# q and k kept at 192 columns and turned in two pieces each, q written twice with zeros

### What does this kernel compute?

```python
h = x @ qkv_w.T + qkv_b                    # x: layer norm of the embedding, C = 192
q, k, v = split into 12 heads of 16
q = rms_norm(q, q_norm_w); k = rms_norm(k, k_norm_w)    # over the 16 values of a head
w = softmax(einsum('bhnd,bhmd->bhnm', q, k) / sqrt(16))
out = einsum('bhnm,bhmd->bhnd', w, v) @ proj_w.T + proj_b
```

### What was edited?

`qk_rows` keeps q and k without padding, so each is turned in two pieces of 96 columns. A piece holds six heads, two in each field of 32 rows: an even and an odd one. k's turned pieces are copied as they are. q's are written twice, with a scale per row that is zero in the rows of the odd heads, and then one that is zero in those of the even heads, so that a matmul over 32 rows gives the scores of one head. The order of the heads within the score banks changes with it, and two memsets at the start go.

```diff
@@ -27,6 +27,7 @@
 HD = D // HEADS
 GROUPS = 3
 CHUNKS = HEADS // GROUPS
+KCUTS = CHUNKS // 2
 HPAD = 32
 NE = 16
 CAP = 64
...
@@ -105,13 +106,14 @@
         xT_pair = arena(4 * P)
         xT = [xT_pair[:, u * 2 * P:(u + 1) * 2 * P] for u in range(2)]
         squares = [arena(2 * HEADS * (HD + 1)).rearrange("p (h d) -> p h d", d=HD + 1) for _ in range(2)]
-        qk_pad = [arena(2 * HEADS * HPAD) for _ in range(2)]
-        turned = arena(4 * CHUNKS * P)
-        kT, qT = ([turned[:, (2 * k + u) * CHUNKS * P:(2 * k + u + 1) * CHUNKS * P] for u in range(2)] for k in range(2))
+        qk_rows = [arena(2 * D) for _ in range(2)]
+        turned = arena(2 * (CHUNKS + KCUTS) * P)
+        qT = [turned[:, u * CHUNKS * P:(u + 1) * CHUNKS * P] for u in range(2)]
+        kT = [turned[:, (2 * CHUNKS + u * KCUTS) * P:(2 * CHUNKS + (u + 1) * KCUTS) * P] for u in range(2)]
         terms_0 = turned[:, 0:8 * D].rearrange("p (k u d) -> p k u d", k=4, u=2)
         words = [arena(2 * D).rearrange("p (u d) -> p u d", u=2) for _ in range(2)]
         terms_2, terms_3 = (arena(8 * D).rearrange("p (k u d) -> p k u d", k=4, u=2) for _ in range(2))
-        arena(WCOL_SPARE - 20 * D - 2 * 2 * HEADS)
+        arena(2 * D * 2 + 2 * KCUTS * P + WCOL_SPARE - 20 * D - 2 * 2 * HEADS)
 
         v_pair = arena(2 * HEADS * HPAD)
         v_aug = [v_pair[:, u * HEADS * HPAD:(u + 1) * HEADS * HPAD] for u in range(2)]
...
@@ -164,8 +166,8 @@
         pair_table = shared[0:MODAL_V * SEG_V, 0:2 * D]
         rawid = shared[:, 2 * D:2 * D + 5 * NSEQ].bitcast(I32).rearrange("p (k n) -> p k n", k=5)
         wrapped = shared[:, 2 * D + 5 * NSEQ:2 * D + 10 * NSEQ].rearrange("p (k n) -> p k n", k=5)
-        qk_norm = sb("qk_norm", [GW, 2])
-        qk_scale = sb("qk_scale", [GW, 1])
+        qk_norm = sb("qk_norm", [GW, 3])
+        qk_scale = sb("qk_scale", [GW, 2])
         mhalf = sb("mhalf", [P, 2, 2])
         expert_iota = sb("expert_iota", [P, NE])
         token_iota = sb("token_iota", [P, NSEQ])
...
@@ -603,14 +605,16 @@
             def kT_in(i, u):
                 act.wait_ge(sem(f"p_kT{u}"), i + 1)
                 freed(act, sem(f"p_sT{u}"), i)
-                S.copy(kT[u][0:GW, :], (psum_t, psum_q[1])[u][0:GW, :]).then_inc(sem(f"kT{u}"), 1)
+                S.copy(kT[u][0:GW, :], (psum_t, psum_q[1])[u][0:GW, 0:KCUTS * P]).then_inc(sem(f"kT{u}"), 1)
 
             def qT_in(i, u):
                 act.wait_ge(sem(f"p_qT{u}"), i + 1)
                 freed(act, sem(f"p_sT{u}"), i)
                 if i == 0:
                     act.wait_ge(sem("qk_scale"), 1)
-                S.activation(qT[u][0:GW, :], (psum_q[0], psum_t)[u][0:GW, :], ACT.Copy, scale=qk_scale[0:GW, 0:1]).then_inc(sem(f"qT{u}"), 1)
+                for odd in range(2):
+                    S.activation(qT[u][0:GW, odd * KCUTS * P:(odd + 1) * KCUTS * P], (psum_q[0], psum_t)[u][0:GW, 0:KCUTS * P],
+                                 ACT.Copy, scale=qk_scale[0:GW, odd:odd + 1]).then_inc(sem(f"qT{u}"), 1)
 
             def guard_in(i, u):
                 act.wait_ge(sem(f"p_guardT{u}"), i + 1)
...
@@ -839,8 +843,6 @@
 
             def blanks():
                 for u in range(2):
-                    V.memset(qk_pad[u], 0.0).then_inc(sem("ones"), 1)
-                for u in range(2):
                     V.memset(guard16[u][:, :], 0.0).then_inc(sem("ones"), 1)
                 for u in range(2):
                     V.memset(squares[u][:, :, HD:HD + 1], RMS_EPS * HD).then_inc(sem("ones"), 1)
...
@@ -869,7 +871,7 @@
 
             def scale_in():
                 dve.wait_ge(sem("const"), 16 * N_CONST)
-                V.scalar_tensor_tensor(qk_scale[:, :], qk_norm[:, 0:1], HD ** 0.5 / ROOT_GAIN ** 2, qk_norm[:, 1:2], ALU.mult, ALU.mult).then_inc(sem("qk_scale"), 1)
+                V.scalar_tensor_tensor(qk_scale[:, :], qk_norm[:, 0:2], HD ** 0.5 / ROOT_GAIN ** 2, qk_norm[:, 2:3].broadcast_to([GW, 2]), ALU.mult, ALU.mult).then_inc(sem("qk_scale"), 1)
 
             def variance(i, src, stats_at, mv_at, tag):
 
...
@@ -947,7 +949,7 @@
                 dve.wait_ge(sem(f"sq{u}"), i + 1)
                 freed(dve, sem(f"p_kT{u}"), i)
                 freed(dve, sem(f"p_qT{u}"), i)
-                V.tensor_tensor(qk_pad[u].rearrange("p (h d) -> p h d", d=HPAD)[:, :, 0:HD],
+                V.tensor_tensor(qk_rows[u].rearrange("p (h d) -> p h d", d=HD),
                                 psum_q[u][:, 0:2 * D].rearrange("p (h d) -> p h d", d=HD),
                                 rs_qk[:, u, :].unsqueeze(2).broadcast_to([P, 2 * HEADS, HD]), ALU.mult).then_inc(sem(f"qk{u}"), 1)
 
...
@@ -1277,12 +1279,15 @@
                 T.matmul(dst, xt[0:HALF, 0:P], w[0:HALF, 0, start:start + width], start=True, stop=False)
                 return T.matmul(dst, xt[0:k1, P:2 * P], w[0:k1, 1, start:start + width], start=False, stop=True)
 
-            def k_pad(u):
-                return qk_pad[u][:, HEADS * HPAD:]
+            by_tile = [2 * GROUPS * k + 2 * g + odd for odd in range(2) for k in range(KCUTS) for g in range(GROUPS)]
+
+            def tile_of(h):
+
+                return h % (2 * GROUPS) // 2, h // (2 * GROUPS), h % 2
 
             def tx(i):
                 pe.wait_ge(sem("xn"), 2 * i + 2)
-                freed(pe, sem("qT1"), i)
+                freed(pe, sem("qT1"), 2 * i)
                 for u in range(2):
                     T.transpose(psum_t[0:HALF, u * 2 * P:u * 2 * P + P], xn[u][:, 0:HALF], ident[:, :])
                     last = T.transpose(psum_t[0:HALF, u * 2 * P + P:(u + 1) * 2 * P], xn[u][:, HALF:D], ident[:, :])
...
@@ -1305,33 +1310,34 @@
                 pe.wait_ge(sem(f"qk{u}"), i + 1)
                 if u == 0:
                     pe.wait_ge(sem("v"), i + 1)
-                for c in range(CHUNKS):
-                    last = T.transpose((psum_t, psum_q[1])[u][0:GW, c * P:(c + 1) * P], k_pad(u)[:, c * GW:(c + 1) * GW], ident[:, :])
+                for c in range(KCUTS):
+                    last = T.transpose((psum_t, psum_q[1])[u][0:GW, c * P:(c + 1) * P], qk_rows[u][:, D + c * GW:D + (c + 1) * GW], ident[:, :])
                 last.then_inc(sem(f"p_kT{u}"), 1)
 
             def tq(i, u):
                 pe.wait_ge(sem(f"qk{u}"), i + 1)
                 if u == 1:
                     pe.wait_ge(sem("kT0"), i + 1)
-                for c in range(CHUNKS):
-                    last = T.transpose((psum_q[0], psum_t)[u][0:GW, c * P:(c + 1) * P], qk_pad[u][:, c * GW:(c + 1) * GW], ident[:, :])
+                for c in range(KCUTS):
+                    last = T.transpose((psum_q[0], psum_t)[u][0:GW, c * P:(c + 1) * P], qk_rows[u][:, c * GW:(c + 1) * GW], ident[:, :])
                 last.then_inc(sem(f"p_qT{u}"), 1)
 
             def gs(i, u):
 
                 pe.wait_ge(sem(f"kT{u}"), i + 1)
-                pe.wait_ge(sem(f"qT{u}"), i + 1)
+                pe.wait_ge(sem(f"qT{u}"), 2 * i + 2)
                 if i == 0:
                     pe.wait_ge(sem("linear"), NPAIR - 1)
                 if u == 0:
                     freed(pe, sem("probs1"), i)
                 else:
                     pe.wait_ge(sem("probs0"), i + 1)
-                for h in range(HEADS):
-                    c, g = divmod(h, GROUPS)
+                for h in by_tile:
+                    g, k, odd = tile_of(h)
+                    c = odd * KCUTS + k
                     rows_ = slice(g * HPAD, (g + 1) * HPAD)
                     last = T.matmul(psum_s[:, g, c * P:(c + 1) * P], qT[u][rows_, c * P:(c + 1) * P],
-                                    kT[u][rows_, c * P:(c + 1) * P], start=True, stop=True)
+                                    kT[u][rows_, k * P:(k + 1) * P], start=True, stop=True)
                 last.then_inc(sem(f"p_guard{u}"), 1)
 
             def tg(i, u):
...
@@ -1341,10 +1347,11 @@
             def sT(i, u):
 
                 pe.wait_ge(sem(f"guard{u}"), i + 1)
-                for h in range(HEADS):
-                    c, g = divmod(h, GROUPS)
+                for h in by_tile:
+                    g, k, odd = tile_of(h)
+                    c = odd * KCUTS + k
                     rows_ = slice(g * HPAD, (g + 1) * HPAD)
-                    T.matmul(psum_s[:, g, c * P:(c + 1) * P], kT[u][rows_, c * P:(c + 1) * P],
+                    T.matmul(psum_s[:, g, c * P:(c + 1) * P], kT[u][rows_, k * P:(k + 1) * P],
                              qT[u][rows_, c * P:(c + 1) * P], start=c == 0, stop=False)
 
             def sub(i, u):
...
@@ -1369,7 +1376,8 @@
                             pe.wait_ge(sem("rank"), RANK_STEPS * b + 5)
                 for h in range(HEADS):
                     c, g = divmod(h, P // HPAD)
-                    cut = (h % GROUPS * CHUNKS + h // GROUPS) * P
+                    tile, k, odd = tile_of(h)
+                    cut = (tile * CHUNKS + odd * KCUTS + k) * P
                     last = T.matmul(psum_m[u][g * HPAD:(g + 1) * HPAD, c * P:(c + 1) * P], v_aug[u][:, h * HPAD:(h + 1) * HPAD],
```

(11 more changed lines are left out.)

### What does the profiler show before the change?

How to read it: one execution, slowest core, us unless ns; L and a number is a source line. 1 busy time by engine, 2 the same in 40 slices (tenths; PEclk the granted TensorE clock), 3 DMA queues, 4 the chain that set the end, 5 groups by cost and what they waited for, 6 DMA issues and landing times.

```text
span 364.7 us, 10053 instructions
## 1 busy us (share of the span) xinstructions
PE 317.1 (87%) x3788; PEld 200.4 (55%) x3802; DVE 273.7 (75%) x758; ACT 195.1 (54%) x328; POOL 183.6 (50%) x179
## 2 busy tenths in 40 slices
PE   8997898799899999889999870786799999999970
PEld 3533666666667777667777640343355655555540
DVE  7676996854879889997757768663788898898940
ACT  2534654533466666646665621253577777787740
POOL 5778580787368671017200154733247667666421
PEclk9996999965999999999999996799699999999996
DMA  3436930224716965190606076179011221222100
GB/s 76 120 96 170 284 106 16 68 47 66 203 30 139 267 120 135 57 253 21 185 15 189 11 216 172 32 213 264 14 54 41 56 67 46 60 56 65 47 11 0
DMA packets 34496, 37.26 MB, mean 102 GB/s; under 512 B 5783, under 2 KB 32189, under 8 KB 34446
## 3 DMA queue, kind: packets, MB, share of 16 engines
q1 hardware_dynamic: 25680, 24.20, 23.3%
q0 software_dynamic: 8192, 11.84, 14.6%
q10 hardware_dynamic: 576, 0.59, 0.5%
HBM read 30.18 MB, written 6.82 MB: 101 GB/s over the span
## 4 chain that ended last, share of the span: by engine, by line
PE 41%; DVE 30%; issue 9%; POOL 5%; DVEq 5%; DMA 3%; SPq 2%; ACT 1%; POOLq 0%
PE psum L1543 7%; PE psum L1277 6%; DVE shared L1220 6%; PE psum L1278 5%; PE psum L1521 4%; DVEq L1224 4%; PE psum L1347 4%; PE psum L1333 3%; PE psum L1526 2%; POOL shared L406 2%; DMA weights<-in_wo 2%; POOL weights L406 2%; DVE small L877 2%; PE psum L1414 2%; PE psum L1533 2%
## 5 line engine op out<-in xcount | busy, mean ns | idle before, releaser
L1220 DVE COPY shared<-weights 128x1152 f32 x120 | 86.0, 772 | 24.9 <-issue 11.4
L749 ACT COPY shared<-weights 128x1152 f32 x40 | 46.1, 1154 | 14.5 <-DVE blk_col L1211 9.1
L537 POOL DMA_INDIRECT tower_out<-shared,oidx x20 | 26.4, 1319 | 44.1 <-DVE shared L1234 39.1
L1543 PE MATMUL psum<-shared 128*32 128x192 f32 x960 | 43.7, 331 | 2.3 <-DVE shared L1234 2.1
L1543 PEld LDWEIGHTS psum<-shared 128*32 128x32 f32 x960 | 30.6, 111 | 20.8 <-issue 15.0
L1521 PE MATMUL psum<-shared 128*32 128x384 f32 x320 | 31.3, 510 | 6.5 <-DVE shared L1220 6.0
L1277 PE MATMUL psum<-shared,weights 96*128 96x192 f32 (+1 forms) x96 | 35.0, 448 | 0.0
L1278 PE MATMUL psum<-shared,weights 97*128 97x192 f32 (+1 forms) x96 | 31.7, 413 | 0.0
L958 DVE TENSOR_REDUCE guard<-psum 128x12 bf16<-128x1536 f32 x16 | 28.1, 1754 | 4.2 <-PE psum L1333 4.2
L445 POOL TENSOR_TENSOR small<-small,mhalf 128x2 f32<-128x2 f32 x16 | 12.4, 773 | 36.1 <-DVE small L885 35.9
L464 POOL TENSOR_TENSOR small<-small,mhalf 128x4 f32<-128x4 f32 x8 | 8.7, 1087 | 37.8 <-DVE small L997 37.8
(11 more groups left out here) (199 smaller groups left out, 692.3 us busy)
## 6 DMA issues: line engine op xcount, KB each, us to landing
weights<-in_wo SPq DMA_DIRECT2D x16, 576.0 KB, 7.2
weights<-in_wi SPq DMA_DIRECT2D x32, 192.0 KB, 4.4
weights<-in_wi SPq DMA_DIRECT2D x32, 96.0 KB, 4.8
token_rows<-shared SPq DMA_DIRECT2D x14, 192.5 KB, 2.5
tower_out<-shared SPq DMA_DIRECT2D x14, 96.0 KB, 2.8
token_rows<-shared ACTq DMA_DIRECT2D x2, 192.5 KB, 3.6
blk_token<-expert_lists,blk_entry POOLq DMA_INDIRECT x20
shared<-token_rows,blk_token POOLq DMA_INDIRECT x20, 3.3
```

The lines of the kernel that those rows point to most:

```text
L537: G.indirect_dma_start(out=out, out_offset=bass.IndirectOffsetOnAxis(ap=oidx[q % 2][:, :], axis=0), in_=res[q % 2], in_offset=None, bounds ...
L749: S.copy(w_now[NB - 1][:, lo:hi], weights[:, bass.ds(last_at[q % 2] + lo, hi - lo)]).then_inc(sem(("wi_last", "wo_last")[part]), 1)
L1220: V.tensor_copy(w_now[k][:, lo:hi], weights[:, bass.ds(at[q % 3][k] + lo, hi - lo)]).then_inc(sem(("wi_now", "wo_now")[part]), 1)
L1543: last = T.matmul(psum[q % 2][k * BT:(k + 1) * BT, 3, 0:D], hidT[:, c * P + k * BT:c * P + (k + 1) * BT], w_now[k][:, WI_COLS + c * D:WI_C ...
```

### What were the times without the change?

| | before |
|---|---|
| time, median of 3 runs | 368.81 us |
| the profiled execution's own span | 364.7 us |
| TensorE matmul, busy | 317.1 us (87%) |
| VectorE, busy | 273.7 us (75%) |
| ScalarE, busy | 195.1 us (54%) |
| GpSimd, busy | 183.6 us (50%) |
| chain that ended last | TensorE 41%, VectorE 30%, issue 9%, GpSimd 5% |

### What was expected?

Around the change mostly VectorE or ScalarE was taken to end last, though TensorE is busy 87%. From 368.8 us, 0.5 us (last turn) and 0.3 us (first turns) were taken off: 368.0 us, range 366.2 to 369.6.

### What happened to the run time?

Slower: a run takes 0.85% more time than it did.

| | before | after |
|---|---|---|
| time, median of 4 runs beside each other | 368.77 us | 371.38 us (370.93 to 372.53) |
| ratio, 95% interval | 1 | 1.0085 (1.0044 to 1.0126) |
| profiled execution: own span | 364.7 us | 370.8 us |
| TensorE matmul, busy | 317.1 us | 311.8 us |
| ScalarE, busy | 195.1 us | 193.5 us |

A forecast was written before the change was run, and what follows sets the result against it.

The forecast's parts named there:

- a scaled eviction of 256 columns: ScalarE's evictions of q and k: scaled about 472 ns, plain 368; sum 1,254 to 1,312 ns, less some 80 ns overlap: level.
- in a steady turn the saving only makes TensorE wait longer for VectorE: Steady turns: second-sequence pieces end early, the next transpose already waits 0.19 us for VectorE; the saving buys little.
- the transposes on the chain of the last turn: Last attention turn: q and k transposes stand on the chain for 0.57 and 0.44 us; halved, they give 0.5 us.
- the first turns: First attention turns, where the order differs: an estimated gain of 0.3 us.
- the two memsets at the start: Start of the kernel: removing the two memsets was counted as nothing.
- a longer half clock: TensorE's gaps keep the clock low half a slice longer: about 2 us net, 370.5 us; chance of slower 0.19.

### Why was the prediction wrong?

The prediction was 368.0 us, 0.8 us faster, from halved transposes that would help only in the last turn; measured were 371.38 us, ratio 1.0085 (1.0044 to 1.0126).

**The main cause.** The change takes 0.43 us of transposing out of TensorE's work for each sequence. In the turn after pair 5 of the eight pairs is turned, VectorE is the slower engine, and TensorE's two waits for it grow from 0.25 and 1.38 us to 0.69 and 1.81 us. That was enough for TensorE's clock to fall from 2.4 to 1.2 GHz for some 7 us (a granted clock of 0.62 and 0.53 at 162 to 166 and 166 to 170 us, where it was 1.00 before), and the attention part is bound by TensorE just then: the chain that ended last runs through TensorE for 13.94 us at a stretch there instead of 11.11. From the multiplication of q and k of pair 5 on VectorE to that of pair 6 it took 24.31 us instead of 21.49. Turning the pieces twice in this turn alone, eight transposes more, brought 21.49 us back and a kernel of ratio 0.9966 (0.9940 to 0.9993); turning them twice in all other turns and not in this one left 24.35 us and 1.0106 (1.0076 to 1.0136); four filler matmuls more in this turn gave 21.50 us and 0.9981 (0.9947 to 1.0014). In the eight profiled executions the fall in this turn is there in the four without that added work and missing in the four with it, the kernel before among them. When the turn came does not explain it: with its multiplication at 151.60 us (the two memsets of the start put back) and 153.90 us (pieces twice in all other turns) the clock fell, at 151.69 us (four fillers) and 153.88 us (pieces twice everywhere) it stayed. The Trainium skill, page "TensorE: Matmul & The Clock Gate", Part 1, says that the default state is throttled and that activity releases the throttle; by that rule removing work from an engine that waits anyway can slow it, and these runs agree.

**Step by step.**

- That a scaled eviction of 256 columns takes about 472 ns and a plain one 368 ns, so that ScalarE's evictions of q and k stay level and the scores of the first sequence start when they did, within 0.1 us: right. It was 469 and 370 ns, and the scores of pair 5 start 2.62 us behind the start of the multiplication in both kernels.
- That in a steady turn the saving only makes TensorE wait longer for VectorE, which the sum put at nothing: the wait is right, 0.63 us where 0.19 us was waited in the turn of pair 4, and from the multiplication of q and k of pair 3 to that of pair 4 a turn takes 19.22 us in both. The price is the step that failed. In one turn of the eight, the one after pair 5 is turned, the longer waits (1.81 for 1.38 and 0.69 for 0.25 us) brought the half clock and 2.82 us.
- That the transposes on the chain of the last turn would give 0.5 us: right, 1.01 us became 0.57. Missed was the turn before it, with another 0.43 us: from pair 6 to pair 7 18.33 us instead of 18.76. Together 0.87 us are won there.
- That the first turns would give 0.3 us: not seen. From the first multiplication to that of pair 5 it took 111.78 us with the change and 111.59 us with all pieces turned twice, so the fewer transposes won nothing there; the kernel before took 110.75, and the eight profiled executions 110.40 to 111.78. What sets this difference is not known.
- That the two memsets at the start cost nothing when they go: not settled. The first multiplication came at 42.48 us instead of 40.93 in the two profiled executions. With the memsets put back it came at 40.46 us; in the five other kernels without them at 41.29 us once and at 42.26 to 42.94 us four times.
- That a longer half clock, half a slice of the page, costs about 2 us net and is the strongest way to the other side: the mechanism was named, and about rightly sized (half clock for 6.8 us, 2.82 us lost for 0.87 us won, 1.95 us net), but it stood outside the sum and had, with all other ways to be slower, a chance of 0.19. It was looked for at the fall that stood in the page before (75 to 92 us), which became no longer (13.7 us instead of 17.1), and not in the turn at 152 to 163 us, where waits of 0.25 and 1.38 us with five fillers between them showed a turn with little to spare.

**What is left.** 1.95 us net is a ratio of 1.0053, which is inside the measured interval and near the 1.0052 (1.0022 to 1.0082) of the change with the memsets put back. The remaining 0.7 us of the median is less than the interval allows for (0.0041, some 1.5 us) and is not settled. The start can carry only a part. Executions of the kernel before whose mean granted clock reads 0.927 or more (0.927 to 0.936 in the three profiled executions with the first multiplication at 40.46 to 41.29 us, at most 0.907 in the others) average 367.8 us over eight, and the others about 0.8 us more; none of the four runs of the change was of that kind (0.898 to 0.903). With 8 in 38 of that kind in the kernel before, this is worth about 0.2 us on average. That the missing memsets made that kind rarer was not shown: without them it came in 2, 3 and 3 of 10 runs (all pieces twice, pieces of pair 5 twice, four fillers), with them put back in 1 of 10.

### What carries over to other kernels?

Before work is taken off TensorE, look at each turn's waits behind it: where it waited for another engine anyway, nothing was won here, and the longer wait cost the clock in the busy stretch that followed. Read the granted clock for the turn with the longest waits, not for the average, and where the clock falls, try work of about the saved length in that one turn. Here a ratio of 1.0085 became 0.9966 with eight transposes and 0.9981 with four filler matmuls.

### What did the runs show of the hardware?

No single wait in this turn was long when the clock fell: the longest was 1.81 us, and 0.43 us less of it (with 0.44 us less in the wait before) or 0.86 us of fillers in it kept the clock at full rate. From 162 to 170 us TensorE was busy all but 0.22 us, and the clock, fallen at about 163 us, still stayed at half until about 170 us.

The granted clock of the start can't be read from the page. The trace of the kernel before holds no record of the clock before 27.0 us, that of the kernel after none before 6.0 us, and the page and the windows print 1.00 there. These timeline lines are the fillers at the start, of the kernel before, whose windows show 1.00 there (the windows from 16 us of the kernel after show 0.50 and 0.62):

```profile
21.32 6.00 PE L1414 MATMUL psum<-shared 128*128 128x512 bf16 x14
```

and after:

```profile
17.95 5.68 PE L1422 MATMUL psum<-shared 128*128 128x512 bf16 x14
```

0.43 and 0.41 us for one matmul of 512 columns, nearly the same, where eight of them took 1.89 us at a granted clock of 1.00 (0.24 us each, in the run with four fillers more). So the kernel before stood at about half rate as well, and a mean granted clock of a whole execution counts such a start as full rate. How the start runs differs between executions: 40.46 to 42.94 us to the first multiplication over the eight profiled ones. The Trainium skill, page "TensorE: Matmul & The Clock Gate", Part 1, says of the ramp at the start that it is run-variable, and these starts agree.
